# An attention and mixture-of-experts layer: ScalarE's work one step behind its producers, and the PSUM banks shared out anew

**Trace summary.** How to read it: one execution, slowest core, us unless ns; L and a number is a source line. 1 busy time by engine, 2 the same in 40 slices (tenths; PEclk the granted TensorE clock), 3 DMA queues, 4 the chain that set the end, 5 groups by cost and what they waited for, 6 DMA issues and landing times.

```text
span 998.4 us, 18569 instructions
## 1 busy us (share of the span) xinstructions
PE 708.7 (71%) x5666; PEld 558.8 (56%) x5729; DVE 698.1 (70%) x1948; ACT 632.5 (63%) x1631; POOL 577.6 (58%) x787
## 2 busy tenths in 40 slices
PE   3477787677577678777776868777777787777670
PEld 1355555445454457665566556556566676676660
DVE  3287866786977677888687767887786986554441
ACT  3399868996689687867786858657775674200110
POOL 5257645764598574536784867547783675243503
PEclk9999897996779799997998989899998897998996
DMA  2812101100231234432544344333434564677761
GB/s 78 245 54 84 60 27 39 49 27 27 81 98 43 67 91 138 140 98 70 148 132 134 99 130 147 93 95 95 131 98 128 154 183 144 194 248 246 234 214 39
DMA packets 95448, 114.79 MB, mean 115 GB/s; under 512 B 11075, under 2 KB 62838, under 8 KB 95350
## 3 DMA queue, kind: packets, MB, share of 16 engines
q1 hardware_dynamic: 91254, 105.22, 35.5%
q0 software_dynamic: 4096, 8.40, 2.7%
HBM read 89.39 MB, written 24.71 MB: 114 GB/s over the span
## 4 chain that ended last, share of the span: by engine, by line
PE 29%; DVE 23%; ACT 15%; issue 12%; POOL 11%; DMA 7%; SPq 2%; ACTq 0%; POOLq 0%; DVEq 0%; PEldq 0%
ACT ering L771 7%; POOL ering L564 6%; DVE nmax L1022 6%; PE tbank L1078 5%; DVE modt L823 5%; PE upbank L1121 5%; PE dnbank L1131 5%; PE misc L1091 4%; ACT tring L695 3%; PE misc L1101 2%; POOL slot_in L627 2%; PE sbank L1146 2%; POOL w2f L637 2%; PE misc L1108 2%; DVE w2f L896 2%
## 5 line engine op out<-in xcount | busy, mean ns | idle before, releaser
L564 POOL TENSOR_TENSOR ering<-ering,rden 128x512 f32<-128x512 f32 (+3 forms) x512 | 358.0, 723 | 289.0 <-DVE rden L810 286.9
L771 ACT ACTIVATE ering<-sbank,nmax 128x512 f32<-128x512 f32 (+3 forms) x512 | 268.8, 530 | 98.9 <-DVE nmax L1022 93.9
L695 ACT ACTIVATE tring<-tbank,hb,hs 128x512 f32<-128x512 f32 (+1 forms) x384 | 265.0, 710 | 68.3 <-PE tbank L1078 64.8
L1022 DVE TENSOR_REDUCE nmax<-sbank 128x1 f32<-128x512 f32 (+3 forms) x512 | 236.7, 483 | 93.4 <-PE sbank L1148 91.9
L823 DVE SCALAR_TENSOR_TENSOR modt<-tring,ha,tbank 128x512 f32<-128x512 f32 (+1 forms) x384 | 249.4, 649 | 67.4 <-ACT tring L695 60.2
L1146 PE MATMUL sbank<-kstack,qstack 128*128 128x256 bf16 (+3 forms) x449 | 126.3, 313 | 150.1 <-ACT ering L771 134.4
L1078 PE MATMUL tbank<-ident,ering 128*128 128x128 f32 x1280 | 218.0, 295 | 15.5 <-POOL ering L564 9.3
L1078 PEld LDWEIGHTS tbank<-ident,ering 128*128 128x128 f32 x1280 | 156.1, 153 | 40.2 <-POOL ering L564 15.5
L1146 PEld LDWEIGHTS sbank<-kstack,qstack 128*128 128x128 bf16 x512 | 52.7, 103 | 203.9 <-ACT ering L771 165.9
L1121 PE MATMUL upbank<-xgT,wt 128*128 128x128 f32 x792 | 114.0, 290 | 19.4 <-DMA wt<-w_folded 13.9
L1131 PE MATMUL dnbank<-wt,w2f 128*128 128x128 f32 x792 | 116.4, 295 | 9.4 <-DVE yb L889 8.3
(11 more groups left out here) (158 smaller groups left out, 689.5 us busy)
## 6 DMA issues: line engine op xcount, KB each, us to landing
wt<-w_folded SPq DMA_DIRECT2D x99, 320.0 KB, 3.3
wt<-L_ffn_W_pack SPq DMA_DIRECT2D x99, 258.0 KB, 2.8
qstack<-q_scratch SPq DMA_DIRECT2D x192, 32.0 KB
xg<-slot_in SPq DMA_DIRECT2D x21, 256.0 KB, 3.1
slot_out<-yb SPq DMA_DIRECT2D x21, 256.0 KB, 4.1
q_scratch<-qpart SPq DMA_DIRECT2D x24, 128.0 KB
k_scratch<-kpart SPq DMA_DIRECT2D x24, 128.0 KB
kstack<-k_scratch SPq DMA_DIRECT2D x32, 96.0 KB
```

The lines of the kernel that those rows point to most:

```text
L564: g.tensor_tensor(e, e, rden[:, n % ERING, i:i + 1].to_broadcast([P, w]), ALU.mult).then_inc(s_prob, 1)
L695: a.activation(tring[:, m % TRING, 0:w], tbank[:, c, 0:w], ACT.Tanh, bias=hb[:, n % H:n % H + 1], scale=hs[:, n % H:n % H + 1]).then_inc(s ...
L771: a.activation(ering[:, n % ERING, P_OFF[q]:P_OFF[q] + w], sbank[:, (CHUNKS * n + Q_BANK[i]) % 2, Q_COL[i]:Q_COL[i] + w], ACT.Exp, bias=nm ...
L1022: v.tensor_reduce(nmax[:, n % ERING, i:i + 1], sbank[:, (CHUNKS * n + Q_BANK[i]) % 2, Q_COL[i]:Q_COL[i] + w], AX.X, ALU.max, negate=True). ...
```

**Timings so far.**

| what | value |
|---|---|
| median of three runs | 1005.69 us |
| the profiled execution, its own time | 1000.48 us |
| its span in the trace | 998.4 us |
| TensorE (matmul) busy | 708.7 us, 71% |
| VectorE busy | 698.1 us, 70% |
| ScalarE busy | 632.5 us, 63% |
| GpSimd busy | 577.6 us, 58% |
| mean granted clock of TensorE | 0.908 of full speed |

**Task.**

```python
att = where(causal, q @ k.T / sqrt(8), -inf)            # per head, 512 x 512
probs = softmax(att)
fire = sigmoid(st * (probs - thr))                      # st, thr, lk: one per head
mod = probs * (fire + lk * (1 - fire))
y = (mod / (sum(mod) + 1e-8)) @ v
x = layernorm(x + y @ W_proj + b_proj)
h = x @ W_in + b_in                                     # per token
route = top2(softmax(h @ W_gate + b_gate)), normalised
eout[e] = relu(h @ W1[e] + b1[e]) @ W2[e] + b2[e]
out = layernorm(x + (sum_e route[e] * eout[e]) @ W_out + b_out)
```

**Patch.**

- Scores are formed one step earlier on TensorE (`SCORES_LAG = -1`), with the same waits for a free bank. VectorE's row maxima stand first in its step instead of last.
- TensorE's transposes stay 7 steps behind but stand right after the scores in its step; the tanh moves from 7 to 8 steps behind, the modulation from 9 to 10. ScalarE's copies out of `misc`, its layer-norm work and its routing exponential come one step after their producers.
- The weighing of values is split into four parts over four steps, each waiting only for the chunks that it reads.
- `misc` has two banks, used in turn, each with its own semaphores.
- Experts have one bank (`moebank`) for both products while attention runs, so that the first product of a tile waits for the subtraction of the tile before; from `LATE_AT` (step 524) on they use the two banks of the scores for the first product and two banks in turn for the second.
- The step numbers of what depends on these are moved by one to eight.

```diff
-BEFORE_IN_BANK = [-1, 0, 0, 1]
+BANK_FREED_AT = [-1, 0, 0, 1]
-T_LAG, STT_LAG = 7, 9
+SCORES_LAG, T_LAG, TANH_LAG, STT_LAG = -1, 7, 8, 10
-PV_AT = [16 * g + 25 for g in range(NG)]
-YT_AT = [16 * g + 27 for g in range(NG)]
-XT_AT, Q_AT, K_AT, V_AT = -31, -29, -27, -20
-YOT_AT, PROJ_AT, LN1_AT, POW1_AT, LN1B_AT = 77, 79, 80, 81, 83
-T1T_AT, H_AT, GATE_AT = 84, 86, 88
+PV_KEYS = [0, 1, 3, 2]
+PV_AT = [16 * g + 24 for g in range(NG)]
+YT_AT = [16 * g + 29 for g in range(NG)]
+XT_AT, Q_AT, K_AT, V_AT = -31, -29, -27, -18
+YOT_AT, PROJ_AT, LN1_AT, POW1_AT, LN1B_AT = 79, 81, 82, 83, 85
+T1T_AT, GATE_AT, H_AT = 87, 89, 94
...
-RELU_LAG = [2, 2, 1, 1, 1]
-DOWN_LAG = [5, 5, 4, 4, 4]
-KEEP_LAG = [7, 7, 5, 5, 5]
+def lags(at, u):          # relu, second product, subtraction
+    return (1, 4, 5) if at >= LATE_AT else (2, 4, 5) if TILE_EVERY[u] > 5 else (1, 2, 3)
...
-        upbank = ps("upbank", [P, 512])
-        dnbank = ps("dnbank", [P, 512])
-        misc = ps("misc", [P, 512])
+        moebank = ps("moebank", [P, 512])
+        misc = ps("misc", [P, 2, 512])
+        def up_bank(n):
+            return sbank[:, n % 2, :] if n >= LATE_TILE else moebank[:, :]
+        def down_bank(n):
+            return (tbank[:, 0, :] if n % 2 and n >= LATE_TILE else moebank[:, :])[:, 0:C]
...
             def misc_free(name, which):
                 n = misc_use(name, which)
-                if n > 1:
-                    pe.wait_ge(misc_emptied, n - 1)
+                if n > 2:
+                    pe.wait_ge(misc_emptied[n % 2], misc_turn(name, which) - 1)
...
-            def weigh_values(b, gr):
+            def weigh_values(b, gr, part):
-                pe.wait_ge(s_mod, CHUNKS * (H * b + GROUP * (gr + 1)))
-                for k in range(NT):
-                    ...
+                k = PV_KEYS[part]
+                first = CHUNKS * (H * b + GROUP * (gr + 1) - 1)
+                pe.wait_ge(s_mod, first + [1, 2, 3, 2][k])
...
             def up(u, j):
-                if n:
-                    pe.wait_ge(s_mid, n)
+                if n < LATE_TILE:
+                    if n:
+                        pe.wait_ge(s_keep, n)
+                elif n < LATE_TILE + 2:
+                    pe.wait_ge(s_exp, NT * HEADS)
+                else:
+                    pe.wait_ge(s_mid, n - 1)
...
-            for step in range(END):
-                n, sub = divmod(step, NT)
+            for step in range(SCORES_LAG, END):
+                n, sub = divmod(step - SCORES_LAG, NT)
```

More of the change, by code:

```diff
@@ L71 @@
 WROW = W1ROW + W2ROW
-ROUTE_AT = [STEPS * (bs[-1] + 1) + 26 for bs in UNITS]
+ROUTE_AT = [STEPS * (bs[-1] + 1) + 27 for bs in UNITS]
 CNT_AT = [r + 4 for r in ROUTE_AT]
@@ L79 @@
 TILE_EVERY = [5.5, 5.5, 3, 2, 2]
+LATE_AT = STEPS * B + 12
 TILE_AT = []
 for u in range(len(UNITS)):
-    t0 = SCATTER_AT[u][-1] + 6
+    t0 = SCATTER_AT[u][-1] + 7
     if u:
-        t0 = max(t0, TILE_AT[u - 1][-1] + 2)
-    TILE_AT.append([t0 + int(TILE_EVERY[u] * j) for j in range(TILES[u])])
-RELU_LAG = [2, 2, 1, 1, 1]
-DOWN_LAG = [5, 5, 4, 4, 4]
-KEEP_LAG = [7, 7, 5, 5, 5]
+        t0 = max(t0, TILE_AT[u - 1][-1] + 3)
+    if TILE_EVERY[u] < 3:
+        t0 = max(t0, LATE_AT)
+    ats = []
+    for j in range(TILES[u]):
+        ats.append(t0 if not j else ats[0] + int(TILE_EVERY[u] * j) if ats[-1] < LATE_AT else ats[-1] + 2)
+    TILE_AT.append(ats)
+def lags(at, u):
+    return (1, 4, 5) if at >= LATE_AT else (2, 4, 5) if TILE_EVERY[u] > 5 else (1, 2, 3)
+RELU_AT, DOWN_AT, KEEP_AT = [[[at + lags(at, u)[k] for at in TILE_AT[u]] for u in range(len(UNITS))] for k in range(3)]
+LATE_TILE = sum(at < LATE_AT for ats in TILE_AT for at in ats)
 XLOAD_AT = [s[-1] + 1 for s in SCATTER_AT]
@@ L92 @@
 for u in range(len(UNITS)):
-    g0 = max([TILE_AT[u][-1] + KEEP_LAG[u] + 4] + [g[-1] + 1 for g in GATHER_AT])
+    g0 = max([KEEP_AT[u][-1] + 4] + [g[-1] + 1 for g in GATHER_AT])
     for s in SCATTER_AT[u + 1:]:
@@ L120 @@
     for g in range(GROUPS[u]):
-        at = TILE_AT[u][XG * g] - 2
-        while at in TAKEN:
+        at = TILE_AT[u][XG * g] - 3
+        while at in TAKEN or (8 <= at % 16 < 13 and at < STEPS * B + 16):
             at -= 1
@@ L145, in misc_use, with misc_bank, misc_turn @@
     return USE_NO[name, which]
+def misc_bank(name, which):
+    return USE_NO[name, which] % 2
+def misc_turn(name, which):
+    return (USE_NO[name, which] + 1) // 2
 def mod_place(n):
@@ L151, in mod_place, with at_tiles @@
     return GROUP + j if n // GROUP % 2 and j < MRING - GROUP else j
-def at_tiles(step, lags):
-    return [(u, j) for u in range(len(UNITS)) for j in range(TILES[u]) if TILE_AT[u][j] + lags[u] == step]
+def at_tiles(step, table):
+    return [(u, j) for u in range(len(UNITS)) for j in range(TILES[u]) if table[u][j] == step]
 def at_batch(step, offset):
@@ L468, in _ @@
                         store_parts(b)
-                for b in at_batch(step, -14):
+                for b in at_batch(step, -13):
                     if b:
@@ L510, in _ @@
                 for b in range(B):
-                    if step == LN2B_AT[b] + 2:
+                    if step == LN2B_AT[b] + 3:
                         sp.wait_ge(s_ln2, b + 1)
@@ L595, in _ @@
                                     ALU.add).then_inc(s_xresb, 1)
-                for n, at in ((0, -28), (1, -26)):
+                for n, at in ((0, -27), (1, -25)):
                     for b in at_batch(step, at):
@@ L599, in _ @@
                             split_rest(b, n)
-                for n, at in ((0, -23), (1, -21)):
+                for n, at in ((0, -22), (1, -20)):
                     for b in at_batch(step, at):
@@ L705, in _ @@
             for step in range(END):
-                for b in at_batch(step, LN1B_AT):
+                for b in at_batch(step, LN1B_AT + 1):
                     if b:
@@ L710, in _ @@
                 for b in range(B):
-                    if step == LN2B_AT[b]:
+                    if step == LN2B_AT[b] + 1:
                         if b:
@@ L726, in _ @@
                 for at, u, g in XTS:
-                    if step == at:
+                    if step == at + 1:
                         m = GROUP0[u] + g
@@ L748, in _ @@
                 for n, at in ((0, Q_AT), (1, K_AT)):
-                    for b in at_batch(step, at):
+                    for b in at_batch(step, at + 1):
                         if b:
                             project_qk(b, n)
-                for n, at in ((0, -25), (1, -23)):
+                for n, at in ((0, -24), (1, -22)):
                     for b in at_batch(step, at):
@@ L755, in _ @@
                             second_part(b, n)
-                for b in at_batch(step, V_AT):
+                for b in at_batch(step, V_AT + 1):
                     if b:
@@ L878, in _ @@
             for step in range(END):
+                n, sub = divmod(step, NT)
+                for i in STEP_TILES[sub] if n < HEADS else []:
+                    w = P * (Q_ORDER[i] + 1)
+                    dve.wait_ge(s_scores, NT * n + SHARERS[i])
+                    v.tensor_reduce(nmax[:, n % ERING, i:i + 1],
+                                    sbank[:, (CHUNKS * n + Q_BANK[i]) % 2, Q_COL[i]:Q_COL[i] + w], AX.X,
+                                    ALU.max, negate=True).then_inc(s_max, 1)
                 for c in range(CHUNKS):
@@ L882, in _ @@
                         modulate(n, c)
-                for u, j in at_tiles(step, KEEP_LAG):
+                for u, j in at_tiles(step, KEEP_AT):
                     n = TILE0[u] + j
@@ L889, in _ @@
                     v.tensor_tensor(yb[:, m % 2, j % XG, :], wt[:, n % WBUF, W1ROW + NC * C:WROW],
-                                    dnbank[:, C * (j % XG):C * (j % XG + 1)], ALU.subtract).then_inc(s_keep, 1)
-                for u, j in at_tiles(step, RELU_LAG):
+                                    down_bank(n), ALU.subtract).then_inc(s_keep, 1)
+                for u, j in at_tiles(step, RELU_AT):
                     n = TILE0[u] + j
@@ L1097, in turn @@
-            def turn(name, which, src, n=NT):
-                misc_free(name, which)
-                for i in range(n):
-                    last = t.transpose(misc[:, P * i:P * (i + 1)], src(i), ident[:, :])
-                last.then_inc(misc_filled, 1)
-            def by_tokens(name, b, lhsT, rhs, width):
-                misc_free(name, b)
+            def weigh_values(b, gr, part):
+                bank = misc_free(f"pv{gr}", b)
+                k = PV_KEYS[part]
+                first = CHUNKS * (H * b + GROUP * (gr + 1) - 1)
+                pe.wait_ge(s_mod, first + [1, 2, 3, 2][k])
+                if part == 0:
+                    pe.wait_ge(s_vaug, b + 1)
+                w = P * (NT - k)
+                for j in range(GROUP):
+                    h = GROUP * gr + j
+                    last = t.matmul(bank[VW * j:VW * (j + 1), P * k:], vaug[:, k, h, :],
```

(49 more changed lines are left out.)

220 lines of the change are left out of this document (102 added, 118 removed).

**Effect.** Run time went down by 1.0%.

The changed kernel took 994.87 us (median of five runs, 990.1 to 997.04) against 1005.69 us before (five runs, 1002.12 to 1008.69): a ratio of 0.9897, 95% interval 0.9865 to 0.993, or 10.8 us faster. The forecast was 970 us. The profiled execution took 990.1 us with a span of 988.1 us at a mean granted clock of 0.909, against 0.908 before, so these two profiles differ by the kernel and not by the clock. It was the fastest of the five: the others had granted clocks of 0.896 to 0.901 and took up to 997.04 us. At 7 us for 0.013 of clock, as between these five runs, that is an estimated 4 to 6 us that the changed kernel may give up to the clock; whether the clock follows from the kernel or the time from the clock the runs do not show.

What follows compares the result with a forecast made beforehand. No engine's work was the limit: engines waiting for each other in order, VectorE fullest, set the time. 1006 - 56 + 20 gave 970 us, 938 to 1004 us at 8 in 10, with 0.74 for faster by over 0.2%.

Steps and rivals of the forecast that it cites:

- 56 us won by putting a step between producers and consumers: Attention steps: one step between each waiting pair saves 42 us in 600, 56 us over attention's some 800 us.
- VectorE's 103.4 us of waits: VectorE's waits, 200 to 800 us: 63.8 us for scores, 39.6 us for tanh; a third to a half goes.
- The term of 20 us against: Attention: TensorE's longer wait for a score bank, transposes behind it, 60-odd tiles waiting on one expert bank; 20 us lost.
- not counted apart: Second misc bank and parted weighing: said to help in the same direction as the shift, given no size of their own.
- a microsecond or two for its banks: Tail, DMA share 0.78: a second bank brings a microsecond or two at most; the chain of indirect transfers stays.

**Why the time fell by a third of what was forecast.**

The forecast was 970 us: 56 us won by putting a step between producers and consumers, 20 us lost to what moves. Measured were 994.87 us against 1005.69 us. The direction was right and the size was not.

**The main cause.** The change moves work within the order of each engine and takes none away, and the waits that it was to remove came back as others. VectorE, the engine that the forecast went by, was idle 130.3 us between 200 and 800 us before and 133.6 us after. With the whole shift in step numbers taken out of the changed kernel and the rest kept, the ratio to the kernel before is 0.9953 (0.9927 to 0.9978), and with the shift 0.9897 (0.9865 to 0.993): the shift won about 6 us where 56 were forecast. The other 5 or so of the 10.8 us belong to the rest of the change: the second bank for projections and turns, the weighing in four parts, the transposes right behind the scores and the experts' new steps, which were not told apart in a kernel without the shift. Each share is known to some 3 or 4 us only.

**The step that failed: that a third to a half of VectorE's 103.4 us of waits would go, and count one for one, 56 us over the attention.** The attention, first modulation to last, took 800.7 us in the profiled execution before and 797.2 us after. The wait for the tanh, 39.6 us, did go. The other, 63.8 us between 200 and 800 us on scores not yet formed, rose to 77.8 us, and the wait for an expert's second product rose there from 1.6 to 36.8 us. What the sum counted as time won was time moved from one producer to another on the same engine. That the wait for the tanh went is no sign of time won: with nothing but the scores ahead and the maxima first it fell to 1.8 us as well, in a kernel that is 11% slower. Read singly, the two waits looked like two faults; the runs fit better with their being the slack of one loop, product, maximum, exponential, next product, with the tanh and the transposes in between.

**What the shift really does.** With the scores a step ahead and the bank waits unchanged, everything else on TensorE stands a step later against ScalarE and VectorE. Put on the kernel before with nothing else but VectorE's maxima first in its step, that took 1114.64 us against 1002.93 us, 11% more: scores, transposes and exponentials fell into a row. Moving tanh and copies a step back makes room for that again. Each part taken out of the changed kernel shows the pairing: without the scores ahead it is 1.6% slower, with tanh and modulation a step sooner 3.3%, with these and the copies' step all out only 0.6%. The prediction took "scores a step ahead" and "tanh a step behind" as two gains that add; each costs without the other, and together they win about 6 us. Scores ahead and maxima first were moved together in every version, so how the 11% divides between the two is open.

**What the two score banks cost.** On a version with one bank for projections and turns and the weighing in one go, a third score bank brought the time from 1039.3 to 1002.57 us, 29 to 44 us by the intervals. TensorE's matmuls waited 83.5 us for a score bank between 200 and 800 us with two and 1.3 us with three. VectorE's wait for scores fell only from 106.5 to 84.1 us, so the banks hold the scores back in part, and the larger part of that wait has another cause, which stays open. A freed bank given to the experts' second product brought 4.3 us, which can't be told from nothing. In the changed kernel itself a third score bank was not tried, as all banks are in use, and neither was one at the price of its second bank for projections and turns with the weighing left in four parts; that two banks hold its scores back too is inferred from this and from its timeline, where TensorE stands 1.04 us before a score until an exponential has left the bank. The Trainium skill, in PSUM — Partial Sum Buffer, under Specifications (TRN2), states that a partition has eight banks of 2 KiB; the kernels here divide eight among scores, transposes, experts and the rest, before and after. The Trainium skill's Perfetto Trace Analysis, under Optimization Strategy, says that the same gap coming back through a stretch, on the engine that should be saturated, can mean too little buffer space for the next tile. No engine is saturated here, but as far as the time goes this case's runs agree, with 36.7 us for one bank.

**The term of 20 us against.** It named a longer wait of TensorE for a score bank; that wait fell from 104.5 to 55.9 us. It named the single expert bank, for which TensorE's matmuls wait 10.5 us between 200 and 800 us; a second bank there brought between 5 us lost and 13 us won, so no cost of it is measured. It named transposes held up by a modulation one step later, and these appeared, 28.0 us of TensorE's time between 200 and 800 us. What the three cost together was not measured.

**The second misc bank and the parted weighing, "not counted apart".** That was the other mis-sizing: a second bank for projections and turns, and the weighing of values in four parts over four steps. With the shift both are needed: without both the changed kernel is 4.6% slower and takes 1039.3 us, more than the kernel before. The weighing in one go alone costs 1.7%, and the second bank, with the weighing in one go, 2.9%. For the parting, ScalarE's wait for the weighed values between 200 and 800 us shows where: it was 7.6 us before, and with the scores ahead it is 63.4 us in one go and 36.5 us in parts; with the scores in their own step, and the parts kept, it is 9.7 us. Without the shift, two banks, the parting and the rest of the bank plan gain only 0.5% on the kernel before. So their worth, too, is mostly to pay for what the shift costs.

**The tail.** Nothing speaks against the forecast of a microsecond or two for its banks, nor do the runs resolve so little: with one bank for each product there again the kernel took 994.57 us, a ratio of 0.9908 against 0.9897. The profiled tails, from the last modulation to the end, are 150.4 us before and 146.0 us after, but 152.3 us in that kernel at the same median, and its attention is 3.6 us longer than in the changed kernel with the same program. A single profiled execution scatters by as much as the stretches differ, so where in time the 10.8 us fell is left open.

**What to carry to other kernels.**

In a loop whose engines wait for each other in order, do not add up waits as savings: follow the loop that a wait belongs to, and count what frees its buffer. A wait that vanishes proves nothing; look whether the engine's idle time and the length of the stretch fell. Asking for work earlier helps only when nothing else holds it; where a buffer does, it can delay what stands behind it in that engine's order. When several changes look like separate gains, cost each one alone: here one of them alone was 11% slower, and the best use of a spare bank was found only by giving it to each in turn.

**What the runs showed that was not expected.**

Moving the scores by one of some 620 steps in TensorE's order, and the maxima from last to first within VectorE's step, with no work added, cost 111.7 us of 1002.93. The granted clock went down with it, from 0.908 in the kernel before to 0.873 in that kernel's profiled execution, and to 0.80 between 200 and 500 us where it was 0.89; TensorE was busy 205.1 of those 300 us, against 221.4 us before. Whether the lower clock is part of the cost or follows from the idle time the runs do not separate.
